# Moving expert-weight loads from GpSimd's queue to SyncE's, and output stores from ScalarE's to GpSimd's

## The diff under test

The weight loads leave GpSimd and go to SyncE, each issued behind a row load. SyncE first issues rows 0 to 5 and weights 0 to 3 alternately, and then for each j rows(j + 6) and weights(j + 4), as long as there are such tiles. The stores leave ScalarE and go to GpSimd, where each waits for its copy alone; before, ScalarE issued store j - 2 behind the Gelu of tile j. The numbers of buffers and all that the waits ask for stay as they were.

```diff
         @block.sync
         def _(sp):
+            def weights(j):
+                after(sp, down_done, j - W + 1)
+                e = sp.value_load(st["owner0"][0:1, j:j + 1], min_val=0, max_val=NE)
+                sp.dma_start(w[j % W][:, :], d["w2"][bass.ds(e, 1), :, :].rearrange("o p c -> p (o c)")).then_inc(w_in[j % W], 16)
+
             def rows(j):
...
+            lead_w, lead_r = W - 2, R - 2
+            for j in range(lead_r):
+                rows(j)
+                if j < lead_w:
+                    weights(j)
             for j in range(TILES0):
-                rows(j)
+                if j + lead_r < TILES0:
+                    rows(j + lead_r)
+                if j + lead_w < TILES0:
+                    weights(j + lead_w)
 
         @block.gpsimd
         def _(gp):
             for j in range(TILES0):
-                after(gp, down_done, j - W + 1)
-                e = gp.value_load(st["owner0"][0:1, j:j + 1], min_val=0, max_val=NE)
-                nc.gpsimd.dma_start(w[j % W][:, :], d["w2"][bass.ds(e, 1), :, :].rearrange("o p c -> p (o c)"))\
-                    .then_inc(w_in[j % W], 16)
+                gp.wait_ge(yr_ready, j + 1)
+                nc.gpsimd.dma_start(d["y0"][j * TILE0:(j + 1) * TILE0, :].rearrange("(p i) c -> p i c", p=P), yr[j % Y][:, :, :])\
+                    .then_inc(y_out[j % Y], 16)
+            for i in range(Y):
+                gp.wait_ge(y_out[i], 16 * ((TILES0 + Y - 1 - i) // Y))
...
         @block.scalar
         def _(a):
-            def store(j):
-                a.wait_ge(yr_ready, j + 1)
-                nc.scalar.dma_start(d["y0"][j * TILE0:(j + 1) * TILE0, :].rearrange("(p i) c -> p i c", p=P), yr[j % Y][:, :, :])\
-                    .then_inc(y_out[j % Y], 16)
-
             for j in range(TILES0):
...
-                if j >= 2:
-                    store(j - 2)
-            store(TILES0 - 2)
-            store(TILES0 - 1)
-            for i in range(Y):
-                a.wait_ge(y_out[i], 16 * ((TILES0 + Y - 1 - i) // Y))
```

## The program it belongs to

```python
logits = an @ router_w + router_b
aff = jax.nn.softmax(logits, axis=-1)
topv, topi = jax.lax.top_k(aff, K_ACT)                                   # K_ACT = 3, E_R = 31
gates = jnp.sum(jax.nn.one_hot(topi, E_R, dtype=aff.dtype) * topv[..., None], axis=-2)
h = jax.nn.gelu(jnp.einsum('bsd,edh->besh', an, re_w1) + re_b1[None, :, None, :], approximate=False)
routed = jnp.einsum('bse,besh,ehd->bsd', gates, h, re_w2) + jnp.einsum('bse,ed->bsd', gates, re_b2)
```

## Where the time went without the edit

| | before |
|---|---|
| median of 3 runs | 2890.93 us (2890.78 to 2894.18) |
| profiled execution | 2896.22 us, its span 2894.6 us |
| granted TensorE clock, mean | 0.819 of full |
| busy share of the span: PE, DVE, ACT, POOL | 77%, 63%, 40%, 35% |
| `experts0`: first row load issued, first issue of the next stage | 1496.61 us, 1614.89 us |
| in 1497 to 1616 us: transfers | 30.93 MB, 260 GB/s |

### One profiled run, no edit

How to read it: one execution, slowest core, us unless ns; L and a number is a source line. 1 busy time by engine, 2 the same in 40 slices (tenths; PEclk the granted TensorE clock), 3 DMA queues, 4 the chain that set the end, 5 groups by cost and what they waited for, 6 DMA issues and landing times. The chain is left out here.

```text
span 2894.6 us, 44712 instructions
## 1 busy us (share of the span) xinstructions
PE 2215.6 (77%) x15735; PEld 1456.0 (50%) x15735; DVE 1825.0 (63%) x3632; ACT 1169.6 (40%) x2599; POOL 999.2 (35%) x1222
## 2 busy tenths in 40 slices
PE   5488887999999999986738326759877756659990
PEld 2254443455555555553437324438766643438880
DVE  8788875667666766664726345969366658943333
ACT  3366655556555655563203232420111115533330
POOL 4512110555555555551753570000000006753330
PEclk8689998899999999996569656975576667869995
DMA  3312121844124310000139441343522002224543
GB/s 117 98 23 46 28 41 55 206 150 164 62 89 150 135 34 1 1 1 9 51 104 280 128 103 44 94 124 98 141 45 44 23 6 52 52 71 168 182 157 93
DMA packets 216752, 251.09 MB, mean 87 GB/s; under 512 B 63062, under 2 KB 197370, under 8 KB 215194
## 3 DMA queue, kind: packets, MB, share of 16 engines
q1 hardware_dynamic: 182426, 201.68, 23.8%
q0 software_dynamic: 14432, 32.21, 3.8%
q10 hardware_dynamic: 19680, 14.42, 1.6%
HBM read 193.03 MB, written 125.41 MB: 110 GB/s over the span
## 5 line engine op out<-in xcount | busy, mean ns | idle before, releaser
L1005 ACT ACTIVATE a_p<-a_s_ps,a_nmax 128x512 f32<-128x512 f32 (+3 forms) x512 | 267.2, 547 | 98.9 <-DVE a_nmax L919 98.9
L919 DVE TENSOR_REDUCE a_nmax<-a_s_ps 128x2 f32<-128x1024 f32 (+3 forms) x256 | 204.9, 821 | 139.0 <-PE a_s_ps L820 134.1
L977 POOL TENSOR_SCALAR a_p<-a_p,a_rden 128x512 f32<-128x512 f32 (+3 forms) x512 | 263.8, 534 | 13.1 <-DVE a_rden L926 13.1
L597 DVE TENSOR_REDUCE a_shift<-a_s_ps 128x2 f32<-128x1024 f32 (+3 forms) x256 | 202.2, 820 | 54.8 <-PE a_s_ps L504 52.9
L1016 ACT COPY a_e<-a_pt_ps 128x1024 f32<-128x1024 f32 (+3 forms) x256 | 174.8, 714 | 111.3 <-PE a_pt_ps L833 111.3
L833 PEld LDWEIGHTS a_pt_ps<-ident,a_p 128*128 128x128 f32 x1280 | 147.7, 141 | 127.1 <-issue 67.8
L662 ACT ACTIVATE a_e<-a_s_ps 128x1024 f32<-128x1024 f32 (+1 forms) x192 | 166.1, 884 | 110.2 <-PE a_s_ps L504 110.0
L815 PE MATMUL a_s_ps<-a_kT,a_qT 64*128 64x512 f32 (+3 forms) x1024 | 191.6, 470 | 7.1 <-ACT a_p L1005 2.4
L833 PE MATMUL a_pt_ps<-ident,a_p 128*128 128x128 f32 x1280 | 174.2, 275 | 17.5 <-ACT a_e L1016 17.5
L2847 DVE TENSOR_TENSOR f_act<-f_silu,f_gu 128x256 f32<-128x256 f32 x156 | 65.7, 421 | 167.1 <-ACT f_silu L2826 166.9
L847 PE MATMUL a_y_ps<-a_e,a_v 128*64 128x512 f32 (+3 forms) x1024 | 154.3, 444 | 9.8 <-DVE acc L938 4.7
(11 more groups left out here) (479 smaller groups left out, 5340.4 us busy)
## 6 DMA issues: line engine op xcount, KB each, us to landing
f_w<-in_wgud SPq DMA_DIRECT2D x39, 768.0 KB, 4.4
l_band<-in_fir_long SPq DMA_DIRECT2D x16, 768.0 KB, 4.6
x_w<-in_w POOLq DMA_DIRECT2D x78, 128.5 KB, 4.0
x_xr<-x_d SPq DMA_DIRECT2D x78, 128.0 KB, 4.0
y_d<-x_yr ACTq DMA_DIRECT2D x78, 128.0 KB, 4.0
parts_d<-p_parts SPq DMA_DIRECT2D x16, 384.0 KB, 2.5
a_qs<-parts_d SPq DMA_DIRECT2D x96, 64.0 KB
a_ks<-parts_d SPq DMA_DIRECT2D x96, 64.0 KB
```

The costliest lines, as they stand in the source:

```text
L597: last = nc.vector.tensor_reduce(shift[n % 2][:, i, :], bank_of("q", g)[:, :, c:c + (i + 1) * P], AX.X, ALU.max, negate=True)
L919: last = nc.vector.tensor_reduce(nmax[g % 4][:, 2 * at:2 * at + 2], s_ps[g % 2][:, :, c:c + width(i)], AX.X, ALU.max, negate=True)
L977: last = nc.gpsimd.tensor_scalar(piece, piece, rden[g % 4][:, 2 * at + h:2 * at + h + 1], 1.0, ALU.mult, ALU.mult)
L1005: last = nc.scalar.activation(p[g % 4][:, h, c:c + width(i)], s_ps[g % 2][:, h, c:c + width(i)], ACT.Exp, bias=nmax[g % 4][:, col], accum_ ...
```

## A guess before measuring

SyncE's issue chain was to bound the expert stage at 2.20 us per tile: 156 issues 1.10 us apart plus the stage's end gave 60 us more, 2951 us; wider spacing added 4.7, forecast 2955 us, 8-in-10 range 2942 to 2985.

## Measured

Change in run time: +2.6%.

The changed kernel takes 2965.56 us (median of 8 runs; one slow run of 3392.12 us, at a granted clock of 0.608 instead of 0.82, is left out of the ratio) against 2890.85 us before: 1.026 times as long, 95% interval 1.0249 to 1.0272, or 74.7 us more. All of it lies in `experts0`. Four events of the two traces cut the stage in three; the first row load is issued at 1496.61 us before and at 1491.37 us after, since the stages ahead ended that far apart: the profiled execution of before took 2896.22 us, 5.4 us above its median, and about as much of it lies ahead of this stage.

A forecast was written before the change was run, and what follows sets the result against it.

The forecast's parts named there:

- The direction: Whole kernel: slower, 60 us more before the allowance for longer spacing; chance of slower 0.92.
- main cause: SyncE in the expert stage: two loads with table-read addresses need 2 x 1.10 = 2.20 us per tile, more than the transfers.
- the sum: Expert stage: 156 issues, last copy and stage end give 1675.3 against 1614.9 us; average spacing 1.13 adds 4.7; forecast 2955 us.
- the end of the stage: Last copy to next stage's first issue: 3.5 us instead of 3.2, for GpSimd's store issue of 0.54 instead of 0.33 us.
- The pace before: Expert stage before the change: held mostly by transfers, DMA always busy at 310 GB/s, some 1.3 us per tile.
- Size of the chain: SyncE's 156 issues in the expert stage: 1.10 us apart; an average of 1.13 adds 4.7 us.
- From the last weight load to the last copy: End of expert stage: 4.7 us with idle transfer engines, against 5.4 us before under full transfers.
- The way to the other side: SyncE: 1.10 us is queue pace or reads overlap issues; 1.3 us per tile, 2889 us; faster 0.04, within 0.2% 0.04.

## Afterwards

### Why the prediction was right

Predicted were 2955 us with a range of 2942 to 2985 us; measured were 2965.56 us against 2890.85 us before. The direction and the main cause were right, and one term of the sum, the end of the stage, was missed. The kernel became slower because SyncE now has to make two addresses from the plan for every tile, one after the other: its loads lie 1.157 us apart on average, which makes 2.3 us per tile where a tile took 1.42 us before.

- **Main cause: right.** The forecast said that SyncE needs 1.1 us for every load whose address it reads from the plan, and that two such loads per tile take 2.2 us where the transfers need 1.3 us. The trace has 116 of 155 steps at 1.09 to 1.12 us, with 2.2 us of waiting for buffers in the whole stage. Taking only the table read, its arithmetic and its check out of the weight loads, bytes and queue unchanged, put a weight load 0.38 us behind the row load and brought the kernel from 2965.6 to 2919.6 us; taking them out of both loads, which then also came from other places of HBM, brought 2888.5 us. So without the addresses made on SyncE the whole loss is gone. Halving the bytes of the row loads with the reads kept left 2965.4 us. The Trainium skill, DMA: Bandwidth & Descriptors, section Issuing engines are not separate DMA queues, says that issuing from several engines saves only the sequencer's time, which is usually small beside the transfer. The trace agrees with the first half: one queue carried both loads at 304 GB/s once the addresses were constant. It differs in the second: here the sequencer's time per transfer, 1.11 us, set the pace.
- **The pace before: read from too short a stretch.** The 1.3 us per tile and the transfers as the limit came from 10 us in which the DMA engines were always busy, but TensorE was busy for 9.47 us of them too. Over 90 us of the stage the transfers were busy 92% of the time at 284 GB/s, and over the whole stage a tile took 1.42 us. This did no harm, since SyncE's 2.2 us are above either.
- **Size of the chain: 4 us short.** An average step of 1.13 us was assumed, without a row that gave it; it was 1.157 us (179.4 us in 155 steps). Of the 155 steps 28 are above 1.2 us. Over 155 steps the difference is 4.2 us. Some of the long steps have a slow table read (up to 541 ns against a median of 268 ns); the cause was not isolated.
- **From the last weight load to the last copy: right.** 4.7 us were assumed, 4.3 us measured.
- **The end of the stage: missed, 6.6 us.** The forecast charged the move of the stores to GpSimd only with its longer issue, 3.5 us from the last copy to the next stage. It was 10.1 us. At the stage's end GpSimd drains for 6.4 us, and now it begins only after the last store has landed. Before, a drain of 7.0 us ran beside the last tiles and stores and ended 0.6 us before ScalarE saw its last store land. With the stores put back on ScalarE, and GpSimd idle, the stretch was 3.2 us, the stage 6.5 us shorter, and the kernel took 2959.0 us. The row for this stood in the trace of before, at the closing line of the stage, but a drain that ends before the others had no effect and was not looked for.
- **The sum.** The forecast's own terms add up to 2956 us, which it gave as 2955. With 4.2 + 6.6 - 0.4 = 10.4 us on top they give 2966.4 us, against 2965.56 us measured; the difference of 0.8 us is within the spread of the runs compared (2963.90 to 2968.95 us). The range held, although it had been set for the spacing of the loads alone and left no room for the end of the stage.
- **The way to the other side: ruled out.** It put the time at 2889 us and needed SyncE's 1.1 us to be its queue's pace for 128 KB, or the next read to overlap an issue. With the weights from constant addresses the trace shows two full transfers issued 0.38 us apart, and no step with a read shorter than 1.09 us was seen among the changed kernel's steps in the timeline. With both addresses constant the kernel did take 2888.5 us, but as a balance: 11.8 us less up to the last weight load, and 6.9 us more behind the last copy.

So the measured 74.7 us are about 69 us because the addresses, which had been made on two engines side by side, are now made on one (from the first row load to the last weight load it takes 69.7 us longer, of which 1.1 us come back before the last copy), and some 7 us of a drain that had been hidden.

### What to carry to other kernels

Count the sequencer's time for every transfer, from one issue to the next on an idle stretch, not the issue's own duration: here 1.10 us against 0.34 us. An engine that reads addresses from a table has a budget of tiles like any other, and two such loads per tile belong on two engines unless the tile takes longer than both; with both addresses constant they shared one here, at 1.27 us per tile and with time to spare for 61 waits in 80 us. Before work is moved to GpSimd's queue, look at what GpSimd does at the end of the stage: in this stage its drain cost nothing as long as its last transfer was issued some 7 us before the others finished.

### What the runs showed of the hardware

- GpSimd's drain at the end of this stage took 7.0 us behind 78 loads, the last issue of 0.54 us included, and 6.4 us behind 78 stores in each of the four kernels that stored from GpSimd. It took 34 ns in the one in which GpSimd had issued nothing in the stage. In the changed kernel it started 0.2 us after GpSimd had seen the last store land, so it was not waiting for the transfer. What it waits for is not shown, nor what sets its length: at the ends of other stages of the kernel before it took between 34 ns and 23.0 us.
- The read of a table entry into a register on SyncE took 268 ns as an instruction (296 ns before the change, under full transfers), but with arithmetic, check and the gaps between them an address from the plan cost some 0.7 us: a load with a constant address followed after 0.38 us instead of 1.10, and a pair of loads took 1.56 us instead of 2.22. The Trainium skill, DMA: Bandwidth & Descriptors, section Latency and other measured facts, has a floor of about 600 ns for such a read; the instruction alone was under it here, the whole address somewhat above it.
- SyncE's steps were 1.14 us on average with row loads of half the size (145 GB/s, 12 of 155 steps above 1.2 us) and 1.157 us with whole ones (171 GB/s, 28 of 155). Whether the load on the transfers or the size of the pieces does this was not tested.
